# A decoder block on one core: query and key units made half by half, the small-norm path, context and value work put elsewhere

## The diff under test

- The first half's way to the cosines (turned rows, small projections, norms, unit rows, query and key projections) is issued ahead of the second half's, on every engine. Newton's steps for the norms run once per half instead of once over both.
- The second half's query and key projections, all values, and the context's turns and centring move behind the cosines; some tiles change their place for it. The zeroing of the maxima's tile and the low-precision copies move on GpSimd.
- The fold's sums move behind the last cosines, and so does the path for tiny norms, which turns a pair's norms once and not per group. The first maxima stand ahead of fold parts.
- Fillers: three ahead of the weights' product go; 19 are put between cosines.
- The fixed orders of the pairs' work change on every engine; the payloads of the first pairs are issued earlier on ScalarE.

```diff
 # tensor engine
-            for h in range(NHALF):
-                if h:
-                    pe.wait_ge(s["q_sb"], h)
-                tcols = tT[:, h * HALF:(h + 1) * HALF, :].rearrange("p b s -> p (b s)")
+            def project_qk(h):
+                tcols = tT[:, h * HALF:(h + 1) * HALF, :].rearrange("p b s -> p (b s)")
                 if h:
+                    pe.wait_ge(s["fold_sb"], 5)
                 t.matmul(ps[6][:], wq, tcols, start=True, stop=True).then_inc(s["proj_ps"], 1)
                 if h:
-                    pe.wait_ge(s["k_sb"], h)
+                    pe.wait_ge(s["w2f_sb"], 1)
                 t.matmul(ps[7][:], wk, tcols, start=True, stop=True).then_inc(s["proj_ps"], 1)
-                pe.wait_ge(s["l_v"], 16)
-                for i in range(HALF):
-                    last = t.matmul(ps[2 + h][:, i * 128:(i + 1) * 128], tT[:, h * HALF + i, :], wv, start=True, stop=True)
-                last.then_inc(s["v_ps"], 1)
...
+            bias_products(0)
+            turn_x(0)
+            pe.wait_ge(s["wT_sb"], 1)
...
+            small_projections(0)
+            turn_x(1)
+            bias_products(1)
+            small_projections(1)
...
+            project_qk(0)
+            turn_units(0)
...
             cosines(0)
-            pe.wait_ge(s["fold_sb"], 2)
+            fill(4, 5)
+            turn_units(1)
+            cosines(1, 4)
+            maxima(0)
+            maxima(1)
+            pe.wait_ge(s["kh_sb"], 2)
+            pe.wait_ge(s["least_sb"], 1)
...
+            cosines(2, 6)
+            fill(6, 2)
+            maxima(2)
+            maxima(3)
+            cosines(3, 6)
...
             for c in range(4):
                 t.matmul(ps[6][:, 0:NQ], fw1T[:, c, :], fwm[:, c, :], start=(c == 0), stop=(c == 3))
...
+            maxima(4)
+            maxima(5)
...
+            turn_maxima(0)
+            maxima(6)
+            maxima(7)
             pe.wait_ge(s["fold_sb"], 4)
             t.matmul(ps[6][:, 0:RIN + D], woT, rin[:], start=True, stop=True).then_inc(s["fold_ps"], 1)
-            cosines(2)
-            turn_maxima(0)
-            turn_ctx(0)
-            maxima(4)
-            maxima(5)
-            centre_ctx(0)
-            turn_ctx(1)
-            cosines(3)
-            centre_ctx(1)
-            maxima(6)
-            maxima(7)
...
+            project_qk(1)
...
-            maxima(8); dots(0); maxima(9); turn_maxima(1); dots(2); mix(0, 0); maxima(10); dots(4); maxima(11); mix(0, 1)
-            project_input(0); turn_back(0); dots(6); turn_att(0); turn_maxima(2); project(0); dots(8); mix(1, 0); maxima(12)
...
+            dots(0); maxima(8); turn_maxima(1); values(0); dots(2); values(1); maxima(9); dots(4); maxima(10); turn_ctx(0)
+            mix(0, 0); maxima(11); mix(0, 1); centre_ctx(0); turn_maxima(2); turn_back(0); dots(6); turn_att(0); project_input(0)
+            project(0); maxima(12); dots(8); mix(1, 0); turn_ctx(1); dots(10); mix(1, 1); centre_ctx(1); turn_back(1); maxima(13)
...
 # vector engine
+            first_guess(0)
+            newton(0)
+            unit_rows(0)
+            first_guess(1)
+            unit_keys(0)
+            newton(1)
+            unit_rows(1)
...
+            gains(0)
+            unit_keys(1)
...
+            gains(1)
             maximum(0)
             maximum(1)
...
+            gains(2)
+            maximum(2)
+            maximum(3)
+            gains(3)
...
 # scalar engine, the end of the pairs
-            logits_scaled(3); x3_copy(2); gate_exp(1); logits_exp(3); residual_copy(2); weights_copy(3); payload(1); payload(2)
-            gate_exp(2); x3_copy(3); residual_copy(3); gate_exp(3); payload(3)
+            qe_copy(3); logits_exp(2); squares_2(3); gate_exp(0); weights_copy(2); payload(0); x2_copy(3); residual_copy(1); gate_exp(1)
+            logits_scaled(3); x3_copy(2); payload(1); logits_exp(3); weights_copy(3); gate_exp(2); x3_copy(3)
+            residual_copy(2); payload(2); residual_copy(3); gate_exp(3); payload(3)
```

More of the change, by code:

```diff
@@ L102, in decoder_block @@
         y1, lg_, pT = (late[:, i] for i in (0, 2, 3))
-        wq, wk, wv, wqk = (G[:, B - 3, i, :] for i in range(4))
+        wqk = G[:, B - 3, 3, :]
+        wq, wk = slot(1)[:, 0:128], slot(1)[:, 128:256]
         wqT = G[:, B - 3, 6:8, :]
@@ L116, in decoder_block @@
         g2r = sb("g2r", [128, 128]); be2r = sb("be2r", [128, 128])
-        wo, woT, gcen = (G[:, 4, i, :] for i in (1, 2, 3))
+        wo = G[:, 4, 1, :]
+        gcen = slot(1)[:, 256:384]
+        wv, woT = slot(1)[:, 1280:1408], slot(1)[:, 1408:1536]
         RIN = D + NQ
@@ L361, in _, with parity_queries @@
                                     ALU.mult, ALU.mult).then_inc(s["lowp"], 1)
-            for h in range(NHALF):
+            def parity_queries(h):
                 hb = slice(h * HALF, (h + 1) * HALF)
@@ L367, in _ @@
                                     ALU.mult, ALU.mult).then_inc(s["qsel"], 1)
+            pool.wait_ge(s["pad_done"], 4)
+            low_precision(0)
+            parity_queries(0)
+            rest_of_constants()
+            g.memset(va[:, :, :, HD:2 * HD], 1.0).then_inc(s["c_va"], 1)
             pool.wait_ge(s["l_rows"], 16 * 2)
@@ L482, in _, with unit_queries @@
                 a.activation(kT[:, hb, :], quads(7), ACT.Identity, bias=bcols[:, 1:2]).then_inc(s["k_sb"], 1)
[L484 to L488, removed]
+            def unit_queries(h):
+                act.wait_ge(s["hT_ps"], 2 * h + 1)
+                for j in range(2):
+                    a.activation(qhm[:, j, h * HALF:(h + 1) * HALF, :], quads(6 * h), ACT.Copy,
+                                 scale=evod[:, j:j + 1]).then_inc(s["qh_sb"], 1)
+            turned_x(0)
+            act.wait_ge(s["wc_ps"], 1)
+            a.activation(wqk, ps[5][:, 0:128], ACT.Copy).then_inc(s["wqk_sb"], 1)
+            act.wait_ge(s["l_bias"], 48)
+            link(a.activation(bcols[:, 2:3], bcols[:, 0:1], ACT.Copy, scale=0.125))
+            squares(0)
+            turned_x(1)
+            squares(1)
+            projected(0)
+            act.wait_ge(s["c_half"], 1)
+            unit_queries(0)
             act.wait_ge(s["fold_ps"], 1)
@@ L514, in add_bo, with values_copy @@
                 a.activation(tT[:, hb, :], tT[:, hb, :], ACT.Identity, bias=gob[:, 1:2]).then_inc(s["tT_bo"], 1)
+            def values_copy(h):
+                act.wait_ge(s["v_ps"], h + 1)
+                if h == 0:
+                    act.wait_ge(s["c_va"], 1)
+                a.activation(va[:, h * HALF:(h + 1) * HALF, :, 0:HD],
+                             ps[6 + h][:].rearrange("p (b n d) -> p b n d", b=HALF, n=NH), ACT.Copy).then_inc(s["v_sb"], 1)
             def ctx_copy(i):
@@ L519, in ctx_copy, with sines @@
                 a.activation(cxT[:, h * HALF:(h + 1) * HALF, :] if i % 2 else craw.rearrange("p (b s) -> p b s", b=HALF),
[L520 to L545, removed]
+                             quads(7), ACT.Copy).then_inc(s["ctxT_sb"], 1)
+            def sines(pr):
+                for k in range(HG * pr, HG * pr + HG):
+                    act.wait_ge(s["cos_ps"], k + 1)
+                    a.activation(group(k), ps[k % 4][:], ACT.Sin, scale=PI_IN).then_inc(s["sin_sb"], 1)
+            sines(0)
+            unit_queries(1)
+            sines(1)
+            sines(2)
+            sines(3)
             act.wait_ge(s["small_known"], 1)
@@ L719, in _, with first_guess, newton, unit_rows @@
             ss, half_i, y, t0, t1 = (nr[:, i] for i in range(5))
-            for h in range(NHALF):
+            def first_guess(h):
                 hb = slice(h * HALF, (h + 1) * HALF)
                 dve.wait_ge(s["sq_sb"], h + 1)
[L723 to L730, removed]
-                link(v.scalar_tensor_tensor(y, t1, 1.5, y, ALU.add, ALU.mult))
-            for h in range(NHALF):
+                link(v.tensor_reduce(t0[:, hb, :], sq[:, hb, :].rearrange("p b (n q) -> p b n q", q=NQ), X, ALU.add))
+                link(v.tensor_scalar(ss[:, hb, :], t0[:, hb, :], 1e-30, None, ALU.max))
+                link(v.tensor_scalar(half_i[:, hb, :].bitcast(I32), ss[:, hb, :].bitcast(I32), 1, None, ALU.logical_shift_right))
+                link(v.tensor_scalar(y[:, hb, :].bitcast(I32), half_i[:, hb, :].bitcast(I32), -1.0, 1597463007.0, ALU.mult, ALU.add))
+            def newton(h):
+                hb = slice(h * HALF, (h + 1) * HALF)
+                for _ in range(3):
+                    link(v.scalar_tensor_tensor(t0[:, hb, :], y[:, hb, :], -0.5, y[:, hb, :], ALU.mult, ALU.mult))
+                    link(v.tensor_tensor(t1[:, hb, :], t0[:, hb, :], ss[:, hb, :], ALU.mult))
+                    link(v.scalar_tensor_tensor(y[:, hb, :], t1[:, hb, :], 1.5, y[:, hb, :], ALU.add, ALU.mult))
+            def unit_rows(h):
                 hb = slice(h * HALF, (h + 1) * HALF)
@@ L738, in _, with unit_keys @@
                                     ALU.mult).then_inc(s["pad_done"], 1)
```

(186 more changed lines are left out.)

179 lines of the change are left out of this document (73 added, 106 removed).

## What the kernel has to compute

```python
x = x + attn(layernorm(x)); x = x + xattn(layernorm(x), ctx, ctx, mask); x = x + ffn(layernorm(x))
# attn
Q, K, V = x @ Wq + bq, x @ Wk + bk, x @ Wv + bv            # per head
qq, kq = Q @ Wc2q + bc2q, K @ Wc2q + bc2q                  # 8 columns per head
qn, kn = norm(qq), norm(kq)
fid = einsum('bnsq,bntq->bnst', qq, kq) / maximum(qn[..., :, None] * kn[..., None, :], 1e-8)
qw = fid * (1.0 + 0.1 * sin(fid * pi))
cw = einsum('bnsd,bntd->bnst', Q, K) / sqrt(16)
heads = softmax(0.5 * qw + 0.5 * cw) @ V
x1 = layernorm(x + heads @ Wo + bo)
qm = (x1 @ W1 + b1) @ Wm + bm
ff = ((tanh(qm) * cos(qm * pi / 4)) @ Wqo + bqo) @ W2 + b2
attn = layernorm(x1 + ff)
# xattn: softmax(masked q @ ctx.T / sqrt(128)) @ ctx
# ffn: top-1 router; each expert: gelu(tokens @ w1[e]) @ w2[e], weighted by the gate's softmax
```

## Where the time went without the edit

| what | value |
|---|---|
| median of 3 runs | 161.07 us (158.94 to 161.28) |
| profiled execution: its time, its span | 158.38 us, 156.6 us |
| TensorE matmuls busy | 132.2 us (84%) |
| VectorE, ScalarE, GpSimd busy | 89.5, 73.7, 63.6 us |
| mean granted TensorE clock | 0.866 of full |
| chain that ended last | PE 57%, DVE 15%, ACT 10%, issue 8%, POOL 5% |

### Profiler output for the unedited kernel

How to read it: one execution, slowest core, us unless ns; L and a number is a source line. 1 busy time by engine, 2 the same in 40 slices (tenths; PEclk the granted TensorE clock), 3 DMA queues, 4 the chain that set the end, 5 groups by cost and what they waited for, 6 DMA issues and landing times.

```text
span 156.6 us, 2872 instructions
## 1 busy us (share of the span) xinstructions
PE 132.2 (84%) x973; PEld 96.2 (61%) x973; DVE 89.5 (57%) x334; ACT 73.7 (47%) x205; POOL 63.6 (41%) x120
## 2 busy tenths in 40 slices
PE   7999999998589999898896974575598899999940
PEld 2457777655246767495674952354333799999930
DVE  6926948896594554967888968878710011122210
ACT  2236796857715415465495557367250233232210
POOL 6763099346000004035233470654870015554570
PEclk9999999999955579959999699555559999999998
DMA  4845999999990000000001001020324920000000
GB/s 125 133 92 144 339 327 356 307 342 345 308 313 21 4 0 0 0 4 0 4 0 33 2 0 36 4 67 34 103 81 104 207 44 20 21 16 7 23 21 10
DMA packets 18790, 15.66 MB, mean 100 GB/s; under 512 B 5647, under 2 KB 14008, under 8 KB 18774
## 3 DMA queue, kind: packets, MB, share of 16 engines
q1 hardware_dynamic: 17444, 14.10, 32.4%
q0 software_dynamic: 896, 1.35, 2.7%
q10 hardware_dynamic: 434, 0.01, 0.2%
HBM read 12.26 MB, written 3.56 MB: 101 GB/s over the span
## 4 chain that ended last, share of the span: by engine, by line
PE 57%; DVE 15%; ACT 10%; issue 8%; POOL 5%; DMA 1%; DVEq 0%; POOLq 0%
PE bank L979 6%; PE bank L1344 6%; PE bank L1357 5%; PE bank L1194 4%; POOL out L443 3%; DVE md L758 3%; PE bank L1060 3%; DVE md L846 3%; PE bank L1242 2%; PE bank L1248 2%; PE bank L1290 2%; PE bank L1243 2%; PE bank L1226 2%; ACT G L524 2%; PE bank L1207 2%
## 5 line engine op out<-in xcount | busy, mean ns | idle before, releaser
L1357 PE MATMUL bank<-w2s,G 128*80 128x128 f32 x128 | 23.5, 274 | 0.1
L962 DVE SCALAR_TENSOR_TENSOR md<-bank,G 80x128 f32<-80x128 f32 x16 | 5.5, 347 | 31.3 <-PE bank L1357 31.3
L443 POOL DMA_INDIRECT out<-md,G x16 | 14.6, 911 | 20.8 <-DVE md L962 14.1
L1344 PE MATMUL bank<-G,w1s 128*128 128x80 f32 x128 | 21.6, 260 | 0.5 <-ACT G L653 0.5
L1344 PEld LDWEIGHTS bank<-G,w1s 128*128 128x128 f32 x128 | 18.8, 191 | 0.7 <-ACT G L653 0.7
L979 PE MATMUL bank<-onesb 128*128 128x512 bf16 x43 | 14.5, 506 | 1.5 <-POOL onesb L306 1.0
L662 ACT ACTIVATE G<-bank 128x320 f32<-128x320 f32 x16 | 7.0, 437 | 18.2 <-PE bank L1344 18.2
L1357 PEld LDWEIGHTS bank<-w2s,G 128*80 128x80 f32 x128 | 14.3, 152 | 0.3 <-ACT G L662 0.3
L817 DVE SCALAR_TENSOR_TENSOR G<-G,bank 128x512 f32<-128x512 f32 x16 | 10.6, 681 | 4.8 <-PE bank L1194 4.8
L751 DVE SCALAR_TENSOR_TENSOR G<-G,bank 128x512 f32<-128x512 f32 x16 | 10.2, 681 | 4.7 <-ACT G L524 4.7
L758 DVE TENSOR_REDUCE md<-bank 128x4 f32<-128x512 f32 x16 | 10.5, 684 | 3.9 <-PE bank L1098 3.9
(11 more groups left out here) (246 smaller groups left out, 301.3 us busy)
## 6 DMA issues: line engine op xcount, KB each, us to landing
w1s<-in_L_ffn_w SPq DMA_DIRECT2D x4, 1024.0 KB, 12.1
slot_tokens<-blank SPq DMA_DIRECT2D x1, 1290.0 KB, 12.8
G<-slot_tokens SPq DMA_DIRECT2D x4, 162.5 KB, 3.8
G<-slot_tokens SPq DMA_DIRECT2D x2, 320.0 KB, 6.1
xs<-in_x SPq DMA_DIRECT2D x2, 256.0 KB, 3.6
G<-in_L_attn_W SPq DMA_DIRECT2D x2, 256.0 KB
cx<-in_ctx SPq DMA_DIRECT2D x1, 512.0 KB, 4.3
mk<-in_mask_BxSxS_fk SPq DMA_DIRECT2D x1, 512.0 KB, 5.7
```

The source lines that it names most:

```text
L443: g.indirect_dma_start(rows, bass.IndirectOffsetOnAxis(ap=xd[:, e, D + 1:D + 2].bitcast(U32), axis=0), eo[:, e, :], None, bounds_check=TOK ...
L1344: last = t.matmul(ps[5 + e % 3][:, c * CAP:(c + 1) * CAP], w1s[:, e, c * 128:(c + 1) * 128], xdT[:, e * CAP:(e + 1) * CAP], start=True, st ...
L1357: last = t.matmul(ps[EO_BANK[e % 3]][0:CAP, 0:128], hT[:, e % 3, c, :], w2s[:, e, c, :], start=(c == 0), stop=(c == 3))
```

## On the chip

New time over old: 1.132, so slower.

The changed kernel takes 180.03 us (median of 4 runs, 178.91 to 183.29) against 160.0 us for the kernel before (158.6 to 161.28, measured beside it): a ratio of 1.132, 95% interval 1.119 to 1.145; the ratio leaves out executions in the slower of two states, so it is not that of the two medians. It is slower by some 20 us where I forecast 4 us faster, and outside the range of 152.5 to 162.5 us.

A forecast was written before the change was run, and what follows sets the result against it. Before the tail of experts the kernel was taken as one long dependency chain. Front -4, moved work +6.5, clock -5.5 and end -1 us sum to -4 us, from 161.1 to 157.0 us, range 152.5 to 162.5 us.

The forecast's parts named there:

- The nineteen fillers close such gaps: Stretch after the maxima: fillers close TensorE's idle gaps, such as 0.38 us busy of 2 us at 40 to 42 us.
- -5.5 us: Stretch after the maxima: about 11 us of work at the lower clock level shrinks by some 5.5 us.
- If the clock holds: Condition for the clock's gain after the maxima, where the granted clock was 0.50: some 5.5 us saved.
- The first dot products were put 4 us earlier: Front: earlier cosines, and fold sums, path test and context taken from between the gains, bring them about 4 us earlier.
- my +6.5 us: Stretch after the maxima: second projection 1.7 us, values 1.8 us and context's products about 3 us move in, at full clock.
- The first part of the front: Front, up to the cosines: working half by half starts them at about 18 us instead of 21.64 us.
- The end: Last stretch before the tokens are sent: earlier payloads free the last pair's reciprocal root from two waiting scatters, about 1 us.
- the way to slower: Clock falls anyway, moved work costs double and the clock's gain is lost: about 165 us; slower by over 2% 0.18.

## Afterwards

### Why the prediction was wrong

**The main cause: the fillers between the cosines made side-by-side work serial.** Each cosine product uses 32 of the array's 128 rows, and the four groups of a set use four different strips. In the kernel before they run side by side: the one set of 16 matmuls that no wait broke up was through in 1.16 us, and all 64 keep TensorE busy for 8.0 us. The change puts a filler, a product over all 128 rows, ahead of each of the last twelve groups. Each group then runs alone, 1.05 us at full clock and 2.00 us at half, and the 64 matmuls take 23.5 us. Twelve one-column products with all rows, added to the kernel before and nothing else changed, gave 178.27 us against 159.95 us; the same twelve products on only 32 rows gave 160.51 us against 160.03 us. That pair shows the cause by itself, at about the size of the whole change (180.03 us).

The page "TensorEngine Tiling (Array Packing)" of the Trainium skill says, under Key Properties, that different tiles can execute in parallel and that changing the tiling mode drains TensorE. The traces agree in the times, with one group in 1.05 us where a filler parts them and four groups in 1.09 us where none does; that it is a drain they do not show.

**"The nineteen fillers close such gaps" was the step that failed.** The sum had no term for the fillers: they were to fall into idle gaps at no cost, and only what they would do to the clock was counted, -5.5 us. In their place the runs showed about 15 us of loss: taking all nineteen away brought the changed kernel from 180.03 to 164.63 us. Their own time, 0.32 us each at full clock and 0.54 us at half, is the lesser part: with the twelve between the groups cut to one column, 0.17 us each, it still took 177.3 us. The price was in what stands to both sides of a filler. The rows were there to see: before, one line of 64 matmuls with a mean of 399 ns had 8.0 us busy, and 64 times 399 ns is 25.5 us, so about three ran at a time.

**"If the clock holds" did not come true either, though the gap was closed.** I had read the fall before (0.38 us busy of 2 us at 40 to 42 us, then a clock of 0.50) as the thing to be filled. From 29 to 54 us TensorE was now busy for 25.00 of 25.00 us, and the granted clock was 0.50, which is 1.2 GHz. Half clock doubled a lone group from 1.05 to 2.00 us. What sets the fall off is not settled: without the fillers it came at about 23 us, with the fillers grouped ahead of each set at 32 to 33 us, with one-column fillers at about 27 us, and with one-column products in the kernel before at 25 us, ahead of the first of them. No run holds the clock fixed, so the split of the loss is an estimate from rows: the last three sets took about 6 us in the kernel before; twelve lone groups, one every 1.16 us at full clock, are 14 us, and at 2.11 us each they are 25 us. So about 8 us of loss needs no lower clock, and some 11 us more come with it.

**The first dot products were put 4 us earlier, and this failed even without fillers.** I counted the fold's products (the small matrices multiplied once) as gone from between the gains and gave them no price where they went. With the fillers taken out the last cosine ended at 36.4 us, 2.2 us earlier than before, but the first dot product came at 50.5 us against 42.5 us: 14.1 us lie between the two, against 3.9 us. In them stand the fold's products, some maxima and the second projection, which takes 2.07 us for the queries and 1.72 us for the keys at half clock, where each took 0.86 us at full clock. Putting the fold's products back between the cosines gave 163.24 us, so their place alone is not the rest of some 5 us that the kernel without fillers keeps against the kernel before. One piece that I had not looked for is in its trace: a VectorE multiplication of two single numbers took 2.11 us instead of 0.17 us, ended together with a large GpSimd addition that the new order had put beside it, and left TensorE idle for 2.03 us. No run takes that piece out alone; with the fold's products put back it took 0.15 us, and that kernel was hardly faster. What share of the rest the clock has stays open too.

The values and the context, most of my +6.5 us, run behind the first dot product. From there to the end the kernel without fillers took 111.6 us against 114.1 us before, so no cost of theirs shows; but the kernel before with the twelve one-column products on all rows also took 111.6 us there (from 67.6 us to the end of its span of 179.2 us), so this is no gain of the new order that the runs show.

**The first part of the front was right.** I estimated the first cosines at about 18 us instead of 21.64 us. With the fillers grouped ahead of each set, where the clock held through the front, they started at 17.90 us; without any filler, with a lower clock from about 9 to 13 us, at 19.10 us. In the changed kernel's own profile the unit rows came at 16.65 us instead of 18.09 us, and with the half clock from 9 to 18 us the cosines started at 21.71 us.

**The end gave nothing.** I expected about 1 us from earlier payloads. From VectorE's last write of the last pair's rows to its last scatter it is 8.1 us (133.35 to 141.48 us) against 7.8 us before (108.79 to 116.58 us). The two scatters ahead of the last root no longer hold it up, but the third pair's then wait 1.11 us and the last pair's 0.98 us for ScalarE.

The forecast did name the clock as the way to slower, at about 165 us. That the kernel without fillers takes 164.63 us is in part chance: the first dot products, 8 us late instead of 4 us early, were not in that sum. The serial cosines, the larger part, it did not have at all.

### What to carry to other kernels

Before you put anything between matmuls, see whether they run side by side: the mean of one times the count against the group's busy time tells it. Products on few rows in different strips should be issued back to back. If fillers are wanted at all, they go ahead of the set and not inside it: inside, the changed kernel took 178.91 us at best, ahead 162.7 us, and without any 162.26 us, so here none paid. An inserted product that keeps to its own group's strip does no harm (160.51 against 160.03 us). Work that is moved out of one stretch gets a price in the stretch where it lands. A busy share of 100% says neither that the clock is up nor that the array does much: look at the granted clock of the stretch.

### What the runs showed of the hardware that I had not expected

- A full-array product of a single column, 0.17 us long, sets apart four groups that else overlap: one group every 1.16 us at full clock instead of four in about 1.1 us. With 32 rows the same product lets groups start 0.04 to 0.05 us apart.
- The granted clock was at the 1.2 GHz level for 25 us in which TensorE showed no idle time, mostly with matmuls on 32 rows, and came back to 1.00 at about 70 us, after the second projections.
- A VectorE multiplication of two single numbers took 2.11 us without fillers and 2.31 us with the fillers grouped, ending within 0.02 us of a GpSimd addition over 128 by 1024 elements in both; before, with no such addition running, it took 0.17 us. That the one waits for the other is read from these times and was not tested.
